# The last stage of a two-layer attention and mixture-of-experts kernel: rows added in pairs from a ring of eight, the last shared products on VectorE

## The edit

The ring `m.fin` gets eight slots (`FR = 8`) and lies in columns 3840 to 7936 of `work`, where before it had four slots in columns 1024 to 3072. SP issues loads 0 to 7 one after the other, then load j + 8 when tile j has been added, ahead of store j; the stores of tiles 12 to 15 wait for VectorE's results. VectorE takes tiles in pairs: the first rows of both, then the second rows of both. The four middle products of group 3 are VectorE's, placed ahead of tiles 0, 2, 6 and 12, and read up from PSUM; ScalarE's copies and GpSimd's products of that group are gone. The results of group 3 come after all adds, each waiting for its own tile's back product (`late_done`). The register loops are written out.

```diff
+FR = 8
-                m.fin = R[:, 1024:3072].rearrange("p (a b c) -> p a b c", a=4, b=2)
+                m.fin = Arena((R, 3840, 7936)).take(FR, 2, D)
...
+                m.fin_in = [one_layer("f", f"fin_in{u}", l) for u in range(FR)]
+                m.late_done = one_layer("f", "late_done", l)
...
+        def store(eng, j):
+            eng.dma_start(out[j:j + 1].rearrange("a t d -> t (a d)"), tile_of(xs, j)).then_inc(B[1].out_done.sem, 16)
...
-            def back(j, u):
-                if due(j - 3):
-                    sp.wait_ge(m.fin_ready.sem, m.fin_ready.at(j - 3))
-                src = yg[1][0:2 * NB * T, :].rearrange("(k n) d -> n k d", k=2)[bass.ds(j * T, T)]
-                sp.dma_start(m.fin[0:T, u], src).then_inc(fin_in[u].sem, 16)
...
-            for j in range(4):
-                back(j, j)
-            with sp.Fori(4, NB - 3, 4) as r:
-                for u in range(4):
-                    store(r + (u - 4), u)
-                    back(r + u, u)
-            for j in range(NB - 4, NB):
-                store(j, j % 4)
+            def fin_load(j):
+                if j >= NB:
+                    return
+                if j >= FR:
+                    sp.wait_ge(m.fin_ready.sem, m.fin_ready.at(j - FR + 1))
+                src = yg[1][0:2 * NB * T, :].rearrange("(k n) d -> n k d", k=2)[j * T:(j + 1) * T]
+                sp.dma_start(m.fin[0:T, j % FR], src).then_inc(m.fin_in[j % FR].sem, 16)
+
+            for j in range(FR):
+                fin_load(j)
+            for j in range(GT * l.early):
+                fin_load(j + FR)
                 sp.wait_ge(m.fin_ready.sem, m.fin_ready.at(j + 1))
+                store(sp, j)
+            for j in range(GT * l.early, NB):
+                sp.wait_ge(m.shared_read.sem, m.shared_read.at(j + 1))
+                store(sp, j)
...
-                        if g == 1 or late:
+                        if g == 1:
...
+                    if c == l.FC - 1 and g >= l.early:
+                        ins.then_inc(m.late_done.sem, 1)
-                if c == l.FC - 1:
+                if c == l.FC - 1 and g < l.early:
                     ins.then_inc(m.shared_done.sem, 1)
...
             def results(l, g):
-                dve.wait_ge(m.shared_done.sem, m.shared_done.at(g + 1))
+                if g < l.early:
+                    dve.wait_ge(m.shared_done.sem, m.shared_done.at(g + 1))
                 for j in (read_order(l) if g == l.early - 1 else range(GT)):
                     xt = tile_of(xs, g * GT + j)
+                    if g >= l.early:
+                        dve.wait_ge(m.late_done.sem, m.late_done.at(j + 1))
...
-            n = own.n
-            with dve.Fori(0, GT * l.early - 3, 4) as r:
-                own.base = r
-                for u in range(4):
-                    add(r + u, u)
-            own.base, own.n = 0, n + GT * l.early
+            for j in range(0, NB, 2):
+                if j in (0, 2, 6, 12):
+                    middle(l, NB // GT - 1, (0, 2, 6, 12).index(j))
+                for b in (j, j + 1):
+                    fin_in = m.fin_in[b % FR]
+                    dve.wait_ge(fin_in.sem, fin_in.at(16 * (b // FR + 1)))
+                    v_.scalar_tensor_tensor(tile_of(xs, b), m.fin[0:T, b % FR, 0], token_w[0:T, b, 0:1], tile_of(xs, b),
+                                            ALU.mult, ALU.add).then_inc(own.sem, own.one())
+                for b in (j, j + 1):
+                    dve.wait_ge(own.sem, own.total() - j - 1 + b)
+                    dve.nop(nofuse=True)
+                    v_.scalar_tensor_tensor(tile_of(xs, b), m.fin[0:T, b % FR, 1], token_w[0:T, b, 1:2], tile_of(xs, b),
+                                            ALU.mult, ALU.add).then_inc(m.fin_ready.sem, 1)
+            dve.wait_ge(m.fin_ready.sem, m.fin_ready.at(NB))
             results(l, NB // GT - 1)
-            dve.wait_ge(m.shared_read.sem, m.shared_read.at(NB))
-            for j in range(GT * l.early, NB):
-                add(j, j % 4)
...
-            for c in range(LAYERS[1].FC):
-                middle(LAYERS[1], NB // GT - 1, c, 2 * LAYERS[1].FC)
```

More of the change, by code:

```diff
@@ L1500, in results, with middle @@
                 tanh_f = tanh_g[0:T, 2 + l.n:3 + l.n]
-                dve.wait_ge(m.shared_done.sem, m.shared_done.at(g + 1))
+                if g < l.early:
+                    dve.wait_ge(m.shared_done.sem, m.shared_done.at(g + 1))
                 for j in (read_order(l) if g == l.early - 1 else range(GT)):
                     xt = tile_of(xs, g * GT + j)
+                    if g >= l.early:
+                        dve.wait_ge(m.late_done.sem, m.late_done.at(j + 1))
                     v_.scalar_tensor_tensor(xt, ps[0:T, 4 + j, 0:D], tanh_f, xt, ALU.mult, ALU.add
                                             ).then_inc(m.shared_read.sem, 1)
+            def middle(l, g, c):
+                m = B[l.n]
+                n = g * l.FC + c
+                r = l.rows(c)
+                dve.wait_ge(m.silu_ready.sem, m.silu_ready.at(n + 1))
+                if (g, c) == (2, 0):
+                    dve.wait_ge(m.shared_done.sem, m.shared_done.at(2))
+                if not l.half(c):
+                    dve.wait_ge(m.up_done.sem, m.up_done.at(ups(l, g, c)))
+                up = ps[r:2 * r, c % 2, 0:GN] if l.half(c) else ps[0:r, 2 + c % 2, 0:GN]
+                v_.tensor_tensor(m.midT_s[0:r, c], m.silu_s[c % 2][0:r], up, ALU.mult
+                                 ).then_inc(m.mid_ready.sem, 1)
             def dispatch(l):
@@ L1697, in shared @@
             def shared(l):
-                m = B[l.n]
-                def middle(g, c):
-                    n = g * l.FC + c
-                    r = l.rows(c)
-                    dve.wait_ge(m.silu_ready.sem, m.silu_ready.at(n + 1))
-                    if (g, c) == (2, 0):
-                        dve.wait_ge(m.shared_done.sem, m.shared_done.at(2))
-                    if not l.half(c):
-                        dve.wait_ge(m.up_done.sem, m.up_done.at(ups(l, g, c)))
-                    up = ps[r:2 * r, c % 2, 0:GN] if l.half(c) else ps[0:r, 2 + c % 2, 0:GN]
-                    v_.tensor_tensor(m.midT_s[0:r, c], m.silu_s[c % 2][0:r], up, ALU.mult
-                                     ).then_inc(m.mid_ready.sem, 1)
                 for g in range(2, l.early):
                     for c in range(l.FC):
-                        middle(g, c)
+                        middle(l, g, c)
                         if c == 0:
@@ L1778, in _ @@
             dve.wait_ge(own.sem, own.total())
-            fin_in = (m.fin_in0, m.fin_in1, m.fin_in2, m.fin_in3)
-            def add(j, u):
-                dve.wait_ge(fin_in[u].sem, fin_in[u].at(16 * (j // 4 + 1) if isinstance(j, int) else 4 * (j - u) + 16))
-                xt = tile_of(xs, j)
-                tw = token_w[0:T, bass.ds(j, 1), :].rearrange("p a k -> p (a k)")
-                v_.scalar_tensor_tensor(xt, m.fin[0:T, u, 0], tw[:, 0:1], xt, ALU.mult, ALU.add
-                                   ).then_inc(own.sem, own.one())
-                dve.wait_ge(own.sem, own.total())
-                v_.scalar_tensor_tensor(xt, m.fin[0:T, u, 1], tw[:, 1:2], xt, ALU.mult, ALU.add
-                                        ).then_inc(m.fin_ready.sem, 1)
-            n = own.n
-            with dve.Fori(0, GT * l.early - 3, 4) as r:
-                own.base = r
-                for u in range(4):
-                    add(r + u, u)
-            own.base, own.n = 0, n + GT * l.early
+            for j in range(0, NB, 2):
[12 more added lines that the diff above has]
+            dve.wait_ge(m.fin_ready.sem, m.fin_ready.at(NB))
             results(l, NB // GT - 1)
-            dve.wait_ge(m.shared_read.sem, m.shared_read.at(NB))
-            for j in range(GT * l.early, NB):
-                add(j, j % 4)
         @block.gpsimd
```

7 lines of the change are left out of this document (removed).

## The program it belongs to

```python
logits = einsum('bsd,de->bse', x, Wr) * SCALE
_, idx = top_k(logits + rb, 2)
w = softmax(take_along_axis(logits, idx))
h = einsum('bsd,edh->bseh', x, W1) * silu(einsum('bsd,edh->bseh', x, W3))
expert_out = einsum('bseh,ehd->bsed', h, W2)
out = einsum('bsed,bse->bsd', expert_out, w_full)
hs = einsum('bsd,dh->bsh', x, Ws1) * silu(einsum('bsd,dh->bsh', x, Ws3))
out = out + einsum('bsh,hd->bsd', hs, Ws2)
x = x + tanh(g_ffn[1]) * out
```

## Baseline

| what | value |
|---|---|
| median of 3 runs | 872.93 us (871.53 to 872.99) |
| the profiled execution: its own time | 870.8 us |
| its span, first to last instruction | 869.1 us |
| mean granted TensorE clock | 0.98 of full speed |
| busy share of the span: TensorE, VectorE, ScalarE, GpSimd | 95%, 44%, 34%, 20% |
| first load of returned rows issued | 842.06 us |
| last add of VectorE ends | 866.78 us |

### One profiled run, no edit

How to read it: one execution, slowest core, us unless ns; L and a number is a source line. 1 busy time by engine, 2 the same in 40 slices (tenths; PEclk the granted TensorE clock), 3 DMA queues, 4 the chain that set the end, 5 groups by cost and what they waited for, 6 DMA issues and landing times.

```text
span 869.1 us, 12839 instructions
## 1 busy us (share of the span) xinstructions
PE 824.1 (95%) x3892; PEld 585.1 (67%) x3892; DVE 378.2 (44%) x1367; ACT 292.6 (34%) x693; POOL 174.9 (20%) x202
## 2 busy tenths in 40 slices
PE   6999999999999999999959999999999999999995
PEld 5787786666667676677647888765656666666653
DVE  4799988432222222222266666569122112211227
ACT  2777774320112222121124555541022222222220
POOL 4111102221001212121121111021113333333221
PEclk9799999999999999999979999999999999999998
DMA  7466569003010010112065473400001111111127
GB/s 193 124 188 195 176 201 357 7 1 124 1 43 25 30 32 31 31 33 76 19 177 187 154 271 117 142 23 1 19 25 49 48 43 43 49 49 43 37 67 211
DMA packets 49707, 79.13 MB, mean 91 GB/s; under 512 B 6278, under 2 KB 32396, under 8 KB 49644
## 3 DMA queue, kind: packets, MB, share of 16 engines
q1 hardware_dynamic: 25936, 37.91, 14.7%
q10 hardware_dynamic: 17804, 24.91, 8.5%
q0 software_dynamic: 5904, 15.50, 5.9%
HBM read 65.43 MB, written 12.87 MB: 90 GB/s over the span
## 4 chain that ended last, share of the span: by engine, by line
PE 73%; DVE 6%; issue 2%; DMA 2%; ACT 1%; SPq 0%; DVEq 0%; POOLq 0%; ACTq 0%
PE ps L1230 25%; PE ps L1249 14%; PE ps L1152 6%; PE ps L1123 6%; PE ps L1260 4%; PE ps L957 2%; PE ps L1077 2%; PE ps L1009 2%; PE ps L1038 2%; PE ps L1044 2%; PE ps L1206 1%; PE ps L1000 1%; PE ps L1108 1%; DMA work<-returned 1%; PE ps L987 1%
## 5 line engine op out<-in xcount | busy, mean ns | idle before, releaser
L1230 PE MATMUL ps<-expert_weights,work 128*128 x616 | 229.2, 521 | 0.7 <-issue 0.7
L1230 PEld LDWEIGHTS ps<-expert_weights,work 128*128 128x128 f32 x616 | 112.9, 191 | 82.4 <-issue 51.3
L1249 PE MATMUL ps<-expert_weights,work 128*128 x532 | 128.3, 384 | 1.6 <-ACT work L860 1.6
L1249 PEld LDWEIGHTS ps<-expert_weights,work 128*128 128x128 f32 x532 | 99.4, 190 | 39.1 <-issue 25.3
L1893 POOL DMA_INDIRECT returned<-work,ints x56 | 55.2, 986 | 281.7 <-PE ps L1206 229.2
L860 ACT COPY work<-ps 128x512 f32<-128x512 f32 x56 | 32.8, 585 | 215.4 <-PE ps L1260 215.4
L1751 DVE TENSOR_TENSOR work<-work,ps 128x512 f32<-128x512 f32 x35 | 24.1, 688 | 132.2 <-PE ps L1230 132.2
L1840 POOL TENSOR_TENSOR x_stream<-x_stream,layer_constants 112x256 f32<-112x256 f32 x32 | 25.6, 800 | 179.2 <-DVE expert_weights L1415 169.8
L1748 DVE SCALAR_TENSOR_TENSOR work<-ps,work 128x352 f32<-128x352 f32 x42 | 24.5, 583 | 85.1 <-ACT work L852 67.4
L1736 DVE COPY work<-ps 128x256 f32<-128x256 f32 x56 | 23.8, 424 | 82.2 <-PE ps L1249 82.2
L1884 POOL DMA_INDIRECT work<-xn_rows,ints x41 | 39.9, 972 | 87.5 <-PE ps L1206 39.5
(11 more groups left out here) (303 smaller groups left out, 1276.9 us busy)
## 6 DMA issues: line engine op xcount, KB each, us to landing
expert_weights<-in_L_ffn_W_dram ACTq DMA_DIRECT2D x24, 512.0 KB, 4.7
work<-in_ctx_dram SPq DMA_DIRECT2D x32, 336.0 KB
expert_weights<-in_L_ffn_w_eDF_dram ACTq DMA_DIRECT2D x8, 704.0 KB, 5.0
expert_weights<-in_L_ffn_w_eDF_dram SPq DMA_DIRECT2D x8, 704.0 KB, 8.8
xn_rows<-expert_weights ACTq DMA_DIRECT2D x32, 112.0 KB, 2.7
work<-returned SPq DMA_DIRECT2D x16, 224.0 KB, 3.3
expert_weights<-mask_rows SPq DMA_DIRECT2D x16, 164.1 KB, 3.6
expert_weights<-in_L_ffn_w_eFD_dram ACTq DMA_DIRECT2D x4, 640.0 KB, 7.0
```

Source lines behind the costliest of these rows:

```text
L1230: ins = mm(ps[:, 2 * half + h, 0:l.FH], m.gT[:, u % 2, k], w.rearrange("p a f -> p (a f)"), start=(k == 0), stop=(k == KD - 1))
L1249: ins = mm(ps[:, 7, 0:D], m.midT[0:r, c], w, start=(c == 0), stop=(c == l.FC - 1))
```

## On the chip

The edit saved 0.54% of the run time.

The changed kernel took **868.73 us** at the median of 20 runs (866.84 to 874.98), the kernel before 873.48 us beside it on the same chips (20 runs, 871.45 to 874.88): a ratio of 0.9946 with a 95% interval of 0.9936 to 0.9955, so 4.7 us less. The forecast was 868.9 us. The profiled execution of the changed kernel has a span of 865.8 us (forecast 865.1) against 869.1 before.

The account below looks back on a forecast made before the run. It took the load ring's latency to bound the kernel's end. Adds until 860.7, results 862.5, stores 865.1 against a span of 869.1: 4.0 us off the median 872.93 gives 868.9 us, range 866.2 to 872.2.

Parts of the forecast that it names:

- The bound: Load ring at the program's end: four slots give 1.22 us per tile by latency, about the 1.25 seen.
- Pairs, 1.60 each: VectorE's adds: a pair of tiles takes 4 x 0.40 = 1.60 us, against 2 x 1.03 in the calm loop.
- rival 3: VectorE's adds: pairs save nothing, 0.92 us a tile; 3.0 us less, 869.9; chance 0.08.
- Products, 0.6 each: Four middle products on VectorE: 0.6 us each, three of them in the chain of adds, 1.8 us.
- What they save is that nothing collides: 0.88 us: Products moved off GpSimd: the saving is the stretched add at 846.13, 1.36 us instead of 0.48.
- rival 5: VectorE's order holds TensorE: fourth product after 861, back products 3.9 us instead of 1.98; about 872.9; chance 0.08.
- once a collision: VectorE's adds before the change: surplus over 1.03 us a tile is load waiting, with one collision at 846.13.
- The load wait, 0.9 at load 15: Tile 15's first add would be at 858.6, load 15 comes at 859.5: 0.9 us more for the adds.
- Data at 289 GB/s: DMA until load 15: 254 GB/s at share 0.88, scaled to 1.0, moves the remaining 4.2 MB by 859.5.
- The end: After the adds at 860.7: results by 862.5, then 0.3 + 2.3 us for stores, span end 865.1.
- the results waited for nothing: TensorE's back products: fourth product at 856.6, TensorE's 1.98 us end near 858.6, so the results aren't held.
- The median: Forecast for the clock: median 872.93 less the span's 4.0 us gives 868.9 us.

Follow-up runs that it names:

- unpaired: The changed kernel with each tile's two adds next to each other again, the second waiting for the first: 869.74 us, 0.9955 of the kernel before.
- gp_three: The changed kernel with the last group's first three middle products on GpSimd, the fourth on VectorE ahead of tile 12: 868.88 us, 0.9951 of the kernel before.
- gpsimd_mid: The changed kernel with all four middle products of the last group on GpSimd again, up copied by ScalarE: 872.91 us, 0.9995 of the kernel before.
- gp_tail: The changed kernel with one GpSimd iota added at its end, into a region nothing reads any more: 873.83 us, 1.0002 of the kernel before.

## Review

### Why the prediction was right, and where its steps failed

- **The bound.** "The ring is bound by its latency more than by its data": shown, with one reserve. With depth 4 the change gains nothing, and with depth 8 the engines moved 301 GB/s on average where before no window passed 254. The ring of eight with the written-out loops gives 2.6 of 3.3 us; the prediction had no term of its own for the loops, and the depth without them was not run.
- **Pairs, 1.60 each.** Measured 1.58. That unpaired ends 1.0 later (rival 3): measured 1.2.
- **Products, 0.6 each.** Measured 0.53 to 0.54 start to start (857.66 to 858.20). The reason was wrong. "What they save is that nothing collides: 0.88 us" is not it: in gp_three two collisions stay and the time is the change's. Moving the fourth product saves it from being locked out and the program from GpSimd's drain. The prediction named neither; with the pairs and without the move, rival 5's late TensorE at half clock is what came, through GpSimd. The reading "once a collision" was wrong too. VectorE's timeline of before has two more stretched adds, while GpSimd's products of 850.78 and 855.51 run, 1.9 us for the three:

```profile
850.97 1.22 DVE L1788 SCALAR_TENSOR_TENSOR x_stream<-work,fixed,x_stream 112x256 f32 x1 [0.15 <-DVE x_stream L1785]
...
856.31 0.75 DVE L1785 SCALAR_TENSOR_TENSOR x_stream<-work,fixed,x_stream 112x256 f32 x1 [0.52 <-DMA work<-returned]
```

So of what the tiles cost over 1.03 us each before, 1.9 us were collisions and not waits for loads.

- **The load wait, 0.9 at load 15.** This is the term that was mis-sized, and its place was wrong. Load 15 landed at 859.37 (forecast 859.5), but VectorE wanted it at 860.2 and not at 858.6, since it had stood for loads 1 to 5: 0.2 + 0.97 + 0.37 + 0.16 = 1.7 us idle. Counted start to start it is 2.0: from 845.10 to the last add's end at 861.44 it is 16.3, of which 8 x 1.58 + 3 x 0.53 = 14.2, and 0.1 for the end of the last add, are work. I summed all bytes up to the last load and not up to each; the first 6 us move at 168 to 253 GB/s, with eight loads sharing it.
- **Data at 289 GB/s.** From 845 to 860 the windows show (253 + 282 + 311 + 353 + 304) / 5 = 301 GB/s, near the scaled 289, and load 15 landed within 0.2 us of the forecast. That is partly luck: at shares of 0.96 to 1.08 the rate of a window ran from 253 to 353, so a full share doesn't fix a rate. "No 3 us window read here comes near it" was true of 358 GB/s before. The Trainium skill, "DMA: Bandwidth & Descriptors" (Specifications), gives that figure; one window of the change comes near it with 353, the mean of five doesn't.
- **The end.** Last result at 863.14 (forecast 862.5), span 2.66 behind it (forecast 2.6). The adds ended 0.7 us later than forecast (861.44 against 860.7): 1.0 more for the load waits (2.0 against 0.1 for load 1 and 0.9 for load 15), 0.1 for the end of the last add, 0.4 less for the products (3 x 0.07) and pairs (8 x 0.02).
- **TensorE.** The fourth product came at 858.27 and not 856.6, TensorE stood 1.74 us, and the results waited for nothing, as forecast.
- **The median.** 868.9 against 868.73. That they agree to 0.2 us is luck in part: the forecast took 4.0 us off a median of 872.93, and measured beside the change the kernel before has 873.48 and the gain is 4.7. The two profiled spans differ by 3.3 only. The profiled execution of before took 870.8 us, less than any of the 20 runs beside the change, so it is not a typical one; where the other 1.4 us of the gain lie, these two traces don't show.

### What to carry to other kernels

When a shallow ring waits for its slots, deepen it first and then price each load's landing, not only the last one's: with all of them queued together the first few came late here, though holding some of them back gained nothing that could be measured. Before a product is left on GpSimd beside VectorE, look for gaps in VectorE's list and at how far GpSimd's last work is from the end; here the span ended 9.5 us after that work at the earliest (9.3 us to the end of the drain). Work moved out of VectorE's tail at the end is soon limited by the engine behind it, so price the next one before counting the gain.

### What the runs showed that was not expected

- GpSimd's closing drain ends 9.3 us after its last work in every profile, whatever that is: an indirect DMA in the change, a product in before and gpsimd_mid, a 0.16 us iota in gp_tail. What it does in that time isn't shown.
- Paired adds without a gap kept a GpSimd product out for 3.9 us (gpsimd_mid, the one profile in which it happened).
- One packet of 16 KB on the instruction queue lies among the loads. In the window from 845.5 to 847 us the queues of the changed kernel show it as:

```profile
q8 instruction: 1, 0.02, 3.9%
```

That is 0.039 x 16 x 1.5 = 0.94 us on one DMA engine. It starts 2.8 to 4.1 us after the first load's issue where VectorE makes all products, and 1.9 to 3.2 us then lie between the landings of loads 1 and 2 (2.8 in the change). Where GpSimd makes products, on a ring of eight, it starts at 5.4 to 6.2 us; there it is 1.4 to 2.0 us between loads 1 and 2, and a second gap of 1.3 to 1.9 us comes between loads 4 and 5. A load's semaphore counts to 16 in the code and VectorE waits for all 16, so a part that lies behind that packet would hold up the whole load; this fits as a part of the early wait. It was not tried by itself, and what decides when the fetch comes stays open.
